# Rounding of the activations moved one tile ahead of the epilogue in an int8-style feed-forward stage

**Profiler page.** The page is one execution under the profiler, slowest core; times in us unless marked ns, Lnnn a source line. Parts: engine busy times, 40 slices in busy tenths (PEclk is TensorE's granted clock), DMA queues, the critical chain, the costliest instruction groups (busy, mean ns, idle before and its releaser), DMA issues. The chain is left out here.

```text
span 1081.1 us, 11068 instructions; the slowest of 8 cores (1065.7 to 1081.1 us)
## 1 busy us (share of the span) xinstructions
PE 705.9 (65%) x3584; PEld 343.1 (32%) x3584; DVE 612.6 (57%) x975; ACT 319.8 (30%) x364; POOL 111.4 (10%) x92
## 2 busy tenths in 40 slices
PE   1319999999999996555413896485650844466662
PEld 1214444444444443444300442042220422223231
DVE  3512345555555434777602797288988556665555
ACT  3743333344444434444300221021111422012210
POOL 0011111111111110000012001200000011110013
PEclk9999999999999997555555898598775876888777
DMA  5357899999999870000099436911220000000001
GB/s 159 141 82 72 78 128 141 152 156 151 154 156 152 81 76 1 1 1 1 1 237 248 136 117 134 157 59 44 74 79 0 1 39 40 39 20 20 39 39 78
DMA packets 116840, 94.20 MB, mean 87 GB/s; under 512 B 101168, under 2 KB 101296, under 8 KB 113584
## 3 DMA queue, kind: packets, MB, share of 16 engines
q0 software_dynamic: 103680, 33.56, 30.7%
q1 hardware_dynamic: 13104, 59.94, 16.6%
HBM read 118.65 MB, written 8.39 MB: 118 GB/s over the span
## 5 line engine op out<-in xcount | busy, mean ns | idle before, releaser
L241 PE MATMUL pF<-aT,wqb 128*128 128x512 bf16 x768 | 292.2, 380 | 15.9 <-DMA wqb<-wqkvT 15.7
L243 PE MATMUL pF<-aT,wqb 128*128 128x512 bf16 x768 | 292.1, 380 | 0.0
L481 PE MATMUL pF<-wpb,sT 128*128 128x512 bf16 x256 | 109.0, 426 | 74.5 <-DMA wpb<-wpT 72.4
L517 PE MATMUL pF<-qk,xqs 128*128 128x512 bf16 x512 | 121.0, 400 | 0.5 <-ACT xqs L775 0.5
L484 PE MATMUL pF<-wpb,sT 128*128 128x512 bf16 x256 | 109.9, 429 | 0.0
L241 PEld LDWEIGHTS pF<-aT,wqb 128*128 128x128 bf16 x768 | 75.3, 98 | 107.8 <-issue 18.0
L243 PEld LDWEIGHTS pF<-aT,wqb 128*128 128x128 bf16 x768 | 75.3, 98 | 91.0 <-issue 1.1
L112 DVE CAST qT<-pF 128x512 bf16<-128x512 f32 x16 | 42.7, 2668 | 85.9 <-PE pF L243 85.9
L228 POOL DMA_DIRECT2D wqb<-wqkvT x48 | 55.0, 1146 | 342.2 <-PE pF L243 273.8
L499 PE MATMUL pH<-ident,qx 128*128 128x128 bf16 x128 | 14.1, 298 | 113.0 <-ACT qx L766 113.0
L112 DVE CAST vT<-pF 128x512 bf16<-128x512 f32 x16 | 42.9, 2683 | 58.4 <-PE pF L243 58.4
(11 more groups left out here) (99 smaller groups left out, 882.8 us busy)
## 6 DMA issues: line engine op xcount, KB each, us to landing
wqb<-wqkvT POOLq DMA_DIRECT2D x48, 512.0 KB, 8.5
ktc<-wkT SPq DMA_DIRECT2D x32, 512.0 KB, 6.9
ktb<-wkT SPq DMA_DIRECT2D x32, 512.0 KB, 3.7
xbuf<-x_att SPq DMA_DIRECT2D x8, 1024.0 KB, 5.5
xr<-x_res SPq DMA_DIRECT2D x8, 1024.0 KB, 10.6
wpb<-wpT POOLq DMA_DIRECT2D x32, 256.0 KB, 9.7
out<-xr SPq DMA_DIRECT2D x8, 1024.0 KB, 3.8
bias_b<-bias SPq DMA_DIRECT2D x1, 1024.0 KB, 4.8
```

Source lines behind the costliest of these rows:

```text
L241: tn.matmul(pa[:, :], wch, aT[:, 1024 * c:1024 * c + 512], start=st, stop=sp)
L243: mm = tn.matmul(pb[:, :], wch, aT[:, 1024 * c + 512:1024 * c + 1024], start=st, stop=sp)
L481: tn.matmul(pF[2 * (idx % 2)][:, :], lhs, wpb[:, 1024 * m:1024 * m + 512], start=st, stop=sp)
L517: mm = tn.matmul(pF[u][:, :], xqs[Mt % 2][:, 128 * c:128 * (c + 1)], qk[:, 2048 * c + 512 * u:2048 * c + 512 * (u + 1)], start=(c == 0), s ...
```

**Timings so far.**

| what | value |
|---|---|
| time, median of 3 runs | 1082.97 us (1081.08 to 1083.43) |
| the profiled execution's own time | 1082.64 us |
| its span, slowest core (spans of 1065.7 to 1081.1 us) | 1081.1 us |
| TensorE matmul busy | 705.9 us (65%) |
| VectorE busy | 612.6 us (57%) |
| ScalarE busy | 319.8 us (30%) |
| GpSimd busy | 111.4 us (10%) |
| VectorE idle before L688, for TensorE's L517 | 82.2 us |

**Task.**

```python
def fake_quant(x, bits, axes):
    qmax = 2.0 ** (bits - 1) - 1.0
    amax = jnp.max(jnp.abs(x), axis=axes, keepdims=True)
    scale = jnp.where(amax > 0, amax / qmax, jnp.ones_like(amax))
    q = jnp.clip(jnp.round(x / scale), -qmax, qmax) * scale
    return x + jax.lax.stop_gradient(q - x)

def _L0_ffn_ref(x, kernel, bias):
    bq = fake_quant(bias, RHS_BITS, -1)
    xq = fake_quant(x, LHS_BITS, -1)
    kq = fake_quant(kernel, RHS_BITS, 0)
    y = jnp.einsum('bsd,df->bsf', xq, kq)      # 2048 x 2048 weights
    y = y + bq[None, None, :]
    y = jax.nn.relu(y)
    return fake_quant(y, LHS_BITS, -1)

x = L0_attn_x                                  # (1, 8192, 2048) f32
x = x + _L0_attn_ref(_layernorm(x, axis=-1), L0_attn_w_qkv, L0_attn_w_proj)
x = x + _L0_ffn_ref(_layernorm(x, axis=-1), L0_ffn_kernel, L0_ffn_bias)
```

**Patch.** The functions `_part2`, `_u2` and the new `_magic`, `_gXiC` and `_gGx` hold the same operations as before. For tile 0 (and `_part2` also for tile 1) they now run inside the loop of 32 steps, at steps 24 to 30. For the other tiles VectorE's iteration `Mt` still does the scales of tile `Mt+1` and the rounding of tile `Mt`, but the epilogue after it is that of tile `Mt-2` instead of `Mt-1`. The order of work on TensorE, GpSimd and the DMA queues is as it was, and so are all buffers.

```diff
@@ VectorE @@
+            hmag = {}
+
+            def _magic(t):
+                v.wait_ge(S_("gU2"), t + 1)
+                hmag[t] = inc(v.tensor_scalar_add(xu2[:, :], xu2[:, :], MAGIC),
+                              "selfV")
+
+            def _gXiC(t):
+                if t >= 1:
+                    v.wait_ge(S_("gGx"), t)
+                else:
+                    v.wait_ge(S_("dMM"), 12)
+                wt(v, hmag[t])
+                inc(v.tensor_scalar(xi32[:, :], xu2[:, :], MAGIC, None,
+                                    ALU.subtract), "gXi")
+
             for i in range(2 * NC):
...
                 inc(v.tensor_scalar_mul(kqb[i % 3][:, :], kti[i % 2][:, :],
                                         cols[:, 48 + ft:49 + ft]), "fKg")
+                if i == 24:
+                    _part2(0)
+                elif i == 26:
+                    _part2(1)
+                elif i == 28:
+                    _magic(0)
+                elif i == 30:
+                    _gXiC(0)
             for j in range(14, 16):
                 _dEvac(v, j)
             for Mt in range(6, 8):
                 hs[Mt] = _eStats1(v, Mt)
...
-            for Mt in range(NT + 1):
+            for Mt in range(NT + 2):
                 if Mt < NT:
-                    if Mt == 0:
-                        _part2(0)
-                    if Mt + 1 < NT:
-                        _part2(Mt + 1)
-                    v.wait_ge(S_("gU2"), Mt + 1)
-                    h_r1 = inc(v.tensor_scalar_add(xu2[:, :], xu2[:, :], MAGIC),
-                               "selfV")
                     if Mt >= 1:
-                        v.wait_ge(S_("gGx"), Mt)
-                    elif Mt == 0:
-                        v.wait_ge(S_("dMM"), 12)
-                    wt(v, h_r1)
-                    inc(v.tensor_scalar(xi32[:, :], xu2[:, :], MAGIC, None,
-                                        ALU.subtract), "gXi")
+                        if Mt + 1 < NT:
+                            _part2(Mt + 1)
+                        _magic(Mt)
+                        _gXiC(Mt)
                     if Mt == 0:
                         v.wait_ge(S_("dMM"), 16)
...
-                k = Mt - 1
+                k = Mt - 2
                 if k >= 0:
@@ ScalarE @@
+            def _gGx(t):
+                s.wait_ge(S_("gXi"), t + 1)
+                if t >= 1:
+                    s.wait_ge(S_("gTp"), 4 * t)
+                else:
+                    s.wait_ge(S_("dMM"), 13)
+                inc(s.copy(qx[:, :], xi32[:, :]), "gGx")
+
             for fidx in range(2 * NC):
...
                     inc(ecopy(s, dst, src), "fFe")
+                if fidx == 26:
+                    _u2(0)
+                elif fidx == 30:
+                    _gGx(0)
                 if fidx >= 16 and fidx % 2 == 0 and fidx >= 18:
                     _sLnexp(s, (fidx - 18) // 2)
...
             for Mt in range(NT + 1):
                 if Mt < NT:
-                    if Mt == 0:
-                        _u2(0)
-                    s.wait_ge(S_("gXi"), Mt + 1)
                     if Mt >= 1:
-                        s.wait_ge(S_("gTp"), 4 * Mt)
-                    else:
-                        s.wait_ge(S_("dMM"), 13)
-                    inc(s.copy(qx[:, :], xi32[:, :]), "gGx")
+                        _gGx(Mt)
                     if Mt + 1 < NT:
                         _u2(Mt + 1)
```

More of the change, by code:

```diff
@@ L645, in _part2 @@
                                            ALU.mult), "gVb")
-            for Mt in range(NT + 1):
-                if Mt < NT:
-                    if Mt == 0:
-                        _part2(0)
-                    if Mt + 1 < NT:
-                        _part2(Mt + 1)
-                    v.wait_ge(S_("gU2"), Mt + 1)
-                    h_r1 = inc(v.tensor_scalar_add(xu2[:, :], xu2[:, :], MAGIC),
-                               "selfV")
-                    if Mt >= 1:
-                        v.wait_ge(S_("gGx"), Mt)
-                    elif Mt == 0:
-                        v.wait_ge(S_("dMM"), 12)
-                    wt(v, h_r1)
-                    inc(v.tensor_scalar(xi32[:, :], xu2[:, :], MAGIC, None,
-                                        ALU.subtract), "gXi")
+            for i in range(2 * NC):
+                ft = i // 2
+                if i >= 4 and i % 2 == 0:
+                    _dEvac(v, (i - 4) // 2)
+                    if i >= 20:
+                        hs[(i - 20) // 2] = _eStats1(v, (i - 20) // 2)
+                v.wait_ge(S_(f"fKt2{i % 2}"), 16 * (i // 2 + 1))
+                wt(v, h_sk[ft])
+                h_qa = inc(v.tensor_scalar_mul(ktb[i % 2][:, :], ktb[i % 2][:, :],
+                                               cols[:, 64 + ft:65 + ft]), "selfV")
+                wt(v, h_qa)
+                h_qb = inc(v.tensor_scalar_add(ktb[i % 2][:, :], ktb[i % 2][:, :],
+                                               MAGIC), "selfV")
+                wt(v, h_qb)
+                h_qc = inc(v.tensor_scalar(ktb[i % 2][:, :], ktb[i % 2][:, :],
+                                           MAGIC, None, ALU.subtract), "selfV")
+                wt(v, h_qc)
+                h_kv = inc(v.tensor_copy(kti[i % 2][:, :], ktb[i % 2][:, :]),
+                           "fKv")
+                if i >= 3:
+                    v.wait_ge(S_("fFt"), 2 * i - 4)
+                wt(v, h_kv)
+                inc(v.tensor_scalar_mul(kqb[i % 3][:, :], kti[i % 2][:, :],
+                                        cols[:, 48 + ft:49 + ft]), "fKg")
+                if i == 24:
[6 more added lines that the diff above has]
+                    _gXiC(0)
@@ L663, in _ @@
+            for j in range(14, 16):
+                _dEvac(v, j)
+            for Mt in range(6, 8):
+                hs[Mt] = _eStats1(v, Mt)
+            for Mt in range(NT + 2):
+                if Mt < NT:
+                    if Mt >= 1:
+                        if Mt + 1 < NT:
+                            _part2(Mt + 1)
+                        _magic(Mt)
+                        _gXiC(Mt)
                     if Mt == 0:
@@ L732, in _, with _u2 @@
         def _(s):
+            def _u2(t):
+                s.wait_ge(S_("gVb"), t + 1)
+                if t == 0:
+                    s.wait_ge(S_("dMM"), 10)
+                else:
+                    s.wait_ge(S_("gXi"), t)
+                inc(s.activation(xu2[:, :], xr[:, 2048 * t:2048 * (t + 1)],
+                                 AF.Identity, bias=cols[:, 32 + t:33 + t],
+                                 scale=cols[:, 40 + t:41 + t]), "gU2")
+            def _gGx(t):
+                s.wait_ge(S_("gXi"), t + 1)
+                if t >= 1:
+                    s.wait_ge(S_("gTp"), 4 * t)
+                else:
+                    s.wait_ge(S_("dMM"), 13)
+                inc(s.copy(qx[:, :], xi32[:, :]), "gGx")
             for fidx in range(2 * NC):
```

**Predicted.** VectorE and TensorE taking turns bound the last stage, VectorE's own work afterwards: five periods at 19.8 us and two at about 15.5 make 130 us instead of 201, so 1083 - 71 = 1012 us, range 1002 to 1030.

**After the run.** The kernel now needs 7.0% less time.

The changed kernel takes 1006.56 us (median of 8 runs, 1004.33 to 1008.07) where the kernel before took 1081.94 us on the same chip. The ratio is 0.9304, 95% interval 0.9293 to 0.9316: 75 us less, where 71 were forecast. Times are medians of all executions; a few (one of the eight of the kernel before, at 1147.99 us) fell in a slower state of the chip, and the ratios leave these out. The profiled execution has a span of 1005.0 us on core 4, its slowest; the spans of the eight cores run from 994.6 to 1005.0 us.

What follows compares the result with a forecast made beforehand.

Steps and rivals of the forecast that it cites:

- A turn between VectorE and TensorE: Last stage, eight feed-forward tiles: neither engine full; VectorE idle 11.0 us of a 30.8 us period, waits that would go.
- VectorE's own work stays, 19.8 us a tile: Last stage: 30.8 - 11.0 = 19.8 us a tile remains, above TensorE's about 14 us of matmuls plus about 2 of transposes.
- The sum, 130 us for the seven periods: Last stage: five periods at 19.8 us and two at about 15.5 make 130 us where 201 were, 71 us less.
- the collision: VectorE, last stage: a one-column operation takes 4.4 us while GpSimd adds the residual; counted as staying in each period.
- The early start of tile 0: Rounding and two statistics parts moved into the loop before, where VectorE was full: about 0.5 us earlier at best.
- The way to the other side: Last stage: TensorE at its lower clock throughout, 31 us a tile, TensorE bounds, about 1097 us; chance of slower 0.03.

**Why the prediction was right.**

The main cause of the 75 us: on VectorE the epilogue of tile k-1 had stood ahead of the rounding of tile k+1; on TensorE the last two column blocks of tile k stood behind the transposes of that rounded tile, and the epilogue of tile k waited for those blocks. So VectorE and TensorE worked in turn. Moving the epilogue behind one more rounding on VectorE made them work side by side. Seven periods from one tile's result to the next fell from 200.8 to 124.1 us, and VectorE's wait for TensorE from 82.2 to 2.9 us. With this order alone, without the early start of the first tile, the kernel took 1006.54 us; the full change took 1006.56.

**A turn between VectorE and TensorE.** The prediction said that neither engine was full and that each waited for the other. VectorE's side is its 82.2 us of waits for TensorE. TensorE's side in the kernel before is its wait for ScalarE's cast of VectorE's rounding, 85.3 us from 871 to 1081 us (busy, mean ns of one, idle before):

```profile
L499 PE MATMUL pH<-ident,qx 128*128 128x128 bf16 x96 | 11.2, 309 | 85.3 <-ACT qx L766 85.3
```

After the change this wait is 13.3 us (860 to 1005 us). The turn was also shown by adding work: 3.5 us more of matmuls in each of five tiles, 17 in all, cost the kernel before 16 us and the changed kernel nothing (1006.51 us).

**VectorE's own work stays, 19.8 us a tile.** The estimate was a tile's period, 30.8 us, less VectorE's idle 11.0 us in it. Measured: 19.57 us, four times. That VectorE bounds was shown by taking GpSimd's residual addition down to one column, which takes no work from VectorE, only its stalls (and shortens GpSimd's own end by about 4 us): the period fell to 15.3 us and the time to 981.3 us.

**The sum, 130 us for the seven periods.** Measured 124.1; this is the term that was mis-sized, by 6 us. The prediction counted five full periods, but the fifth has no statistics of a further tile to turn into scales; only the stall beside GpSimd stays there, on the rounding (5.35 us instead of 1.23), so it took 17.6 us instead of 19.8 (2.2 us). For the two last it charged an epilogue of 11.3 us and the whole 4.4 us of the collision (15.7, written as about 15.5); there the first operation beside GpSimd reads PSUM (1.40 us for two, no longer than otherwise), and only the bias addition behind it stalls, 5.38 us instead of 2.29. So these took 14.1 us, 11.0 of epilogue and 3.1 of stall, instead of 15.5 us each (2.8 us). The other 0.9 us are 0.2 a period.

**The early start of tile 0 gains nothing.** The forecast was 0.5 us at best. With it alone, and the epilogue in its old place, the kernel took 1081.91 us, ratio 0.9992 (0.9981 to 1.0002). The prediction put this down to VectorE being full there, so that the second tile's rounding ends no earlier; in the trace of that kernel TensorE does wait, 0.74 us, for the cast of that rounding before it goes on to the third column block. The trace adds a second reason: the first product waits for copies on ScalarE that stand behind the last tile's statistics in program order, 8.6 us after TensorE's transposes were done.

**The way to the other side, TensorE at its lower clock level, which would have given about 1097 us.** It did not happen. In the steady stretch the granted clock was 0.93 of full speed (870.9 to 949.2 us), where before it was 0.77 (870.2 to 1030 us). In the changed kernel, where TensorE had stood idle for 4.7 us, its next 16 transposes took 1.86 us at a granted clock of 0.50 (1.2 GHz); after 2.6 us and after no gap they took 1.05 us at 1.00 (2.4 GHz). With the added matmuls, where the longest gap of the stretch was 0.6 us, its clock was 1.00 (870 to 965 us). So the denser the order was, the higher the clock, as the prediction argued. The clock came with the gain and is not its cause: the busy time of the stage's 512 matmuls fell only from 121.0 to 116.6 us, and that of its transposes from 14.1 to 10.9.

**What to carry to other kernels.**

Where engine A's list of waits names B, and B's names A or an engine that only passes A's work on (here ScalarE's cast), look for a turn: work out each engine's own time for one tile (its period less its idle time), and if both are well under the period, put an in-order engine's tail work for a tile behind its head work for a later tile. The new period is then the larger of the two own times, here 19.6 us of VectorE against about 15 of TensorE. Count the first and last tiles on their own, because they have other work, and before moving a prologue earlier check on every engine in between what stands ahead of its consumer.

**What the runs showed of the hardware.**

While GpSimd adds 128x2048 residuals (4.5 us), VectorE's operations on SBUF stand still in some forms and not in others. A one-column addition with two SBUF inputs that starts 0.1 us behind it took 4.43 us and 0.16 us without it; a bias addition with two SBUF inputs took 5.38 us instead of 2.29; a rounding from SBUF to SBUF took 5.35 us instead of 1.23; the scaling that reads PSUM took its usual 1.40 us for two in the middle of it. GpSimd can be the one that waits: where a VectorE addition to 128x2048 values from SBUF to SBUF had started 0.2 us ahead of it (950.37 us), that addition kept its 1.22 us and GpSimd's took 5.36 us instead of 4.5. In this kernel these stalls add up to 4 x 4.27 + 4.12 + 2 x 3.09 = 27.4 us; without them the seven periods were 102.1 us, only 22.0 less, since the two last tiles then waited 5.1 us for TensorE.

The Trainium skill (SBUF — State Buffer, section "Who interferes with whom") says that a VectorE instruction with two SBUF inputs contends with a GpSimd instruction that reads SBUF, that a tensor_scalar in a 2-port mode does too, and that one with at most one SBUF input outside those modes does not. The 4.43 us of the one-column addition, the 5.38 us of the bias addition and the unchanged 1.40 us of the PSUM scaling agree. So do the 5.35 us of the rounding, if it runs in such a mode; the trace does not name the mode.
